# Two attention layers on one core: a second even head turned by transfers, scores of two pairs in a row, and new instruction orders

## What was changed

`MOVED` gains pair 1 of the first layer, so two of four even heads are turned by transfers, with one more split of a high part on ScalarE and of a low part on VectorE, both from SBUF. TensorE's order in the first layer puts the scores of both pairs of a half iteration together, and the turned even head later. The lists of ScalarE, VectorE, GpSimd and SyncE are put into new orders in both layers. At the start the first pair's query and key weights get transfers and a split of their own ahead of the others, and the warming matmuls are of 512 columns in float16. At the end the last odd head is turned by TensorE rather than by a transfer, with six idle matmuls behind it. The diff is cut to its core.

```diff
@@ -50,8 +50,9 @@
 ALL = 2 * GRAPHS
 FIRST_J, LAST_J = -3, ALL + 2
 PEEL = 4
-WARM_UP, WARM_AGAIN = 30, 8
-MOVED = ((3,), ())
+KEEP_BUSY = 6
+WARM_UP, WARM_AGAIN = 30, 4
+MOVED = ((1, 3), ())
 POOL_ODD = ((1, 3), (0,))
 
...
@@ -436,6 +440,14 @@
         def output_norm(g):
 
             return (x_norm, GRAPHS + 1) if g.is_number(ALL - 1) else (y_norm, g.n + 1)
+
+        def is_last_pair(g, p):
+
+            return g.is_number(ALL - 1) and p == LAYER1.pairs - 1
+
+        def turned_odd():
+
+            return score_ps[0][0][:, :].rearrange("p (q k n) -> p q k n", q=NT, k=NT)
 
         def nodes_of(array, g):
...
@@ -577,51 +590,57 @@
                 if it.layer is LAYER0:
                     for p in (0, 2):
                         if p == 2:
+                            transpose_attention(last, 1)
+                        transpose_odd(Graph(it, 0), p)
+                        if p == 2:
                             transpose_input(Graph(it, 2))
                         if p == 0:
                             if not it.fixed or it.j >= -1:
                                 load_input(Graph(it, 3))
-                        transpose_odd(Graph(it, 0), p)
+                            transpose_attention(last, 0)
+                            transpose_even(Graph(it, 0), p + 1)
+                        transpose_odd(Graph(it, 0), p + 1)
                         if p == 2:
-                            transpose_attention(last, 1)
                             transpose_even(Graph(it, 0), p + 1)
                         if p == 0:
-                            transpose_attention(last, 0)
                             load_adjacency(Graph(it, 2))
-                        transpose_odd(Graph(it, 0), p + 1)
...
             load_input(Graph(iteration_of(0), 0))
-            load_input(Graph(iteration_of(0), 1))
             for b in range(2):
                 sp.sem_inc(stored[b], DMA)
             for tile, row in ((gamma_b, gamma), (beta_b, beta)):
                 sp.dma_start(tile[:, :], row.partition_broadcast(P)).then_inc(affine_loaded, DMA)
-            for k in range(2):
-                rows = wqkv0[:, k * LAYER0.inner:(k + 1) * LAYER0.inner]
-                for e in range(ET):
-                    sp.dma_start(of_role(stage0, LAYER0, k)[:, e],
-                                 rows[e * P:(e + 1) * P].rearrange("p (r n) -> p r n", n=P)).then_inc(
-                                     qk_weights_loaded, DMA)
+            load_queries_keys(0, P, first_weights_loaded)
+            load_input(Graph(iteration_of(0), 1))
+            load_queries_keys(P, LAYER0.inner, qk_weights_loaded)
             sp.dma_start(of_values(stage0, LAYER0), wqkv0[:, 2 * LAYER0.inner:].rearrange(by_row, p=P)).then_inc(
                 v_weights_loaded, DMA)
             sp.dma_start(stage_o0, wo0.rearrange(by_row, p=P)).then_inc(out_weights_loaded, DMA)
...
@@ -751,27 +771,27 @@
                 if it.layer is LAYER0:
                     input_statistics(after_next)
                     split_attention(last, 0)
+                    add_bias(last)
+                    masks(it)
+                    odd_low(Graph(it, 0), 1)
+                    split_attention(last, 1)
                     if after_next.live and after_next.layer is LAYER0:
                         affine(after_next)
-                    odd_low(Graph(it, 0), 1)
                     finish_statistics(finished_graph(it))
                     split_input(after_next)
-                    split_attention(last, 1)
-                    masks(it)
                     odd_low(Graph(it, 0), 3)
-                    add_bias(last)
                 else:
-                    masks(it)
                     if Graph(it, -2).layer is LAYER1:
                         split_attention(Graph(it, -2), 0)
+                    split_input(after_next)
                     if last.layer is LAYER0:
                         split_attention(last, 0)
-                    split_input(after_next)
                     odd_low(Graph(it, 0), 0)
                     finish_statistics(finished_graph(it))
+                    masks(it)
+                    add_bias(last)
                     if last.layer is LAYER0:
                         split_attention(last, 1)
-                    add_bias(last)
 
             over_graphs(pool, iteration)
 
...
@@ -931,47 +957,51 @@
                 last = Graph(it, -1)
                 if it.layer is LAYER0:
                     for p in (0, 2):
-                        high_parts(it, 2 * p - 1)
                         if p == 2:
-                            split_input(Graph(it, 2))
-                        even_high(*pairs_back(it, p + 1, 2))
+                            split_attention(last, 1)
+                        if p == 0:
+                            split_attention(last, 0)
                         exponentials(Graph(it, 0), p, 0)
                         exponentials(Graph(it, 0), p, 1)
                         high_parts(it, 2 * p)
+                        split_weights(it, p)
                         odd_high(Graph(it, 0), p)
-                        if p == 2:
-                            split_attention(last, 1)
-                            finish_output(finished_graph(it), (0,))
-                        if p == 0:
-                            split_attention(last, 0)
-                        split_weights(it, p)
-                        if p == 0:
-                            norm_input(Graph(it, 2))
                         even_high(Graph(it, 0), p)
                         high_parts(it, 2 * p + 1)
                         exponentials(Graph(it, 0), p + 1, 0)
+                        if p == 2:
+                            split_input(Graph(it, 2))
+                        exponentials(Graph(it, 0), p + 1, 1)
+                        even_high(Graph(it, 0), p + 1)
                         high_parts(it, 2 * p + 2)
                         split_weights(it, p + 1)
+                        odd_high(Graph(it, 0), p + 1)
                         if p == 2:
                             moved_high(Graph(it, 0), p + 1)
+                        if p == 0:
+                            moved_high(Graph(it, 0), p + 1)
+                        high_parts(it, 2 * p + 3)
+                        if p == 0:
+                            norm_input(Graph(it, 2))
+                        if p == 2:
+                            finish_output(finished_graph(it), (0,))
                             finish_output(finished_graph(it), (1,))
-                        exponentials(Graph(it, 0), p + 1, 1)
-                        odd_high(Graph(it, 0), p + 1)
...
@@ -1174,44 +1213,47 @@
                 if it.layer is LAYER0:
                     for p in (0, 2):
                         mask_pair(Graph(it, 0), p)
-                        even_low(*pairs_back(it, p + 1, 2))
+                        low_parts(it, 2 * p - 1)
+                        mask_pair(Graph(it, 0), p + 1)
+                        low_parts(it, 2 * p)
+                        split_weights(it, p)
                         invert_sums(*pairs_back(it, p, 2))
-                        low_parts(it, 2 * p - 1)
                         normalise_pair(*pairs_back(it, p, 2))
-                        low_parts(it, 2 * p)
+                        low_parts(it, 2 * p + 1)
                         odd_low(Graph(it, 0), p)
-                        mask_pair(Graph(it, 0), p + 1)
-                        low_parts(it, 2 * p + 1)
+                        if p == (0 if it.fixed and it.j == FIRST_J else 2):
+                            input_statistics(Graph(it, 3))
+                        even_low(Graph(it, 0), p)
                         odd_low(Graph(it, 0), p + 1)
-                        even_low(Graph(it, 0), p)
+                        even_low(Graph(it, 0), p + 1)
                         invert_sums(*pairs_back(it, p + 1, 2))
                         low_parts(it, 2 * p + 2)
                         normalise_pair(*pairs_back(it, p + 1, 2))
+                        output_statistics(it, 2 * p + 2)
                         if p == 2:
                             moved_low(Graph(it, 0), p + 1)
-                        output_statistics(it, 2 * p + 2)
-                        if p == (0 if it.fixed and it.j == FIRST_J else 2):
-                            input_statistics(Graph(it, 3))
-                        split_weights(it, p)
+                        if p == 0:
+                            moved_low(Graph(it, 0), p + 1)
                         split_weights(it, p + 1)
                 else:
                     p = 0
                     if Graph(it, -1).layer is LAYER1:
+                        normalise_pair(*pairs_back(it, p + 1, 4))
                         low_parts(it, 2 * p - 2)
                         odd_low(*pairs_back(it, p + 1, 2))
                     mask_pair(Graph(it, 0), p)
                     low_parts(it, 2 * p - 1)
-                    even_low(*pairs_back(it, p + 1, 2))
```

(90 more changed lines are left out.)

28 lines of the change are left out of this document (15 added, 13 removed).

## The program it belongs to

```python
h = (x - mu) * jax.lax.rsqrt(var + LN_EPS) * gamma + beta
qkv = h @ w_qkv.T
q, k, v = jnp.split(qkv, 3, axis=-1)
...
scores = jnp.where(mask[:, None], scores * SCALE, MIN_SCORE)
probs = jax.nn.softmax(scores, axis=-1)
out = jnp.einsum('bhij,bjhd->bhid', probs, v)
return out @ w_out.T + b_out
...
x = _layernorm(x + _L0_gnn_ref(x, adj, ...), axis=-1)
x = _layernorm(x + _L1_gnn_ref(x, adj, ...), axis=-1)
```

## Where the time went without the edit

| | before |
|---|---|
| median of 3 runs | 948.5 us (948.09 to 949.95) |
| profiled execution, its time and its span | 949.48 us, 947.8 us |
| busy: PE, DVE, ACT, POOL | 96%, 92%, 88%, 76% of the span |
| mean granted TensorE clock | 0.986 |
| low half of a turned even head, from PSUM (L1121) | 684 ns each on DVE |
| low half of a moved even head, from SBUF (L1113) | 686 ns each on DVE |
| high half of the same from PSUM (L858), from SBUF (L867) | 595 ns, 637 ns each on ACT |
| landing of a turned odd head (`oddT`) | 3.1 us from its issue |

### Its profile

One profiled execution on the slowest core, in us unless ns is written; L12 is line 12 of the kernel. 1 busy time (PEld: TensorE's weight loads), 2 busy tenths in 40 slices (PEclk: granted clock), 3 DMA queues, 4 the chain that ended last, 5 costly groups with the idle time before them and its releaser, 6 DMA issues. The chain is left out here.

```text
span 947.8 us, 36994 instructions
## 1 busy us (share of the span) xinstructions
PE 907.7 (96%) x11822; PEld 717.8 (76%) x11822; DVE 869.2 (92%) x2963; ACT 835.9 (88%) x1800; POOL 720.5 (76%) x871
## 2 busy tenths in 40 slices
PE   7889999999999999999999999989999999999985
PEld 5567777777777777777777778778888888888863
DVE  4899999999999999999999999989999999999984
ACT  4788989998999899899989999888899999999973
POOL 4467777887777787778778776687788888888853
PEclk8999999999999999999999999999999999999996
DMA  7378776666666666666666676768767676767763
GB/s 200 76 126 130 127 128 134 127 132 130 134 127 136 130 133 125 135 133 130 133 130 133 125 135 125 116 124 121 145 139 151 139 151 143 148 144 146 150 122 84
DMA packets 443382, 125.53 MB, mean 132 GB/s; under 512 B 422080, under 2 KB 443072, under 8 KB 443328
## 3 DMA queue, kind: packets, MB, share of 16 engines
q1 hardware_dynamic: 443328, 124.84, 67.5%
HBM read 16.25 MB, written 8.39 MB: 26 GB/s over the span
## 5 line engine op out<-in xcount | busy, mean ns | idle before, releaser
L883 ACT ACTIVATE prob<-score_ps,low_max 128x256 f32<-128x256 f32 x768 | 312.9, 477 | 42.5 <-DVE low_max L1143 41.5
L1143 DVE CUSTOM_DVE_ANT_0 score_ps<-score_ps,mask 128x256 f32<-128x256 f32 x768 | 302.7, 457 | 19.1 <-issue 9.5
L1227 PE MATMUL work_ps<-hT,w_hi 128*128 128x256 f16 x1536 | 261.2, 274 | 4.8 <-DMA hT<-h_split 2.8
L1227 PE MATMUL work_ps<-hT,w_lo 128*128 128x256 f16 x768 | 210.5, 274 | 0.0
L690 POOL TENSOR_TENSOR attn_split<-attn,attn_split 128x512 f16<-128x512 f32 x95 | 114.4, 1204 | 70.0 <-ACT attn_split L839 69.3
L706 POOL TENSOR_TENSOR prob_split<-prob,prob_split 128x512 f16<-128x512 f32 x96 | 111.7, 1164 | 73.2 <-ACT prob_split L867 73.2
L1227 PEld LDWEIGHTS work_ps<-hT,w_hi 128*128 128x128 f16 x1536 | 143.3, 98 | 23.3 <-DVE y L1021 2.3
L1227 PE MATMUL work_ps<-wo_hi,attnT 128*128 128x256 f16 x768 | 138.6, 276 | 0.3 <-DVE qk_lo L1004 0.2
L1004 DVE SCALAR_TENSOR_TENSOR qk_lo<-work_ps,qk_hi 128x512 f16<-128x512 f32 x192 | 130.8, 681 | 8.3 <-ACT qk_hi L793 8.3
L1227 PE MATMUL work_ps<-w_hi,hT 128*128 128x512 f16 (+1 forms) x512 | 133.8, 326 | 0.0
L793 ACT ACTIVATE qk_hi<-work_ps 128x512 f16<-128x512 f32 x192 | 115.4, 602 | 10.6 <-PE work_ps L1227 10.2
(11 more groups left out here) (89 smaller groups left out, 2541.4 us busy)
## 6 DMA issues: line engine op xcount, KB each, us to landing
mid<-in_x SPq DMA_DIRECT2D x32, 256.0 KB, 2.8
out<-y_out SPq DMA_DIRECT2D x32, 256.0 KB, 2.4
adj_in<-in_adj SPq DMA_DIRECT2D x64, 64.0 KB, 2.1
oddT<-prob_split SPq DMA_TRANSPOSE x192, 3.1
attnT<-attn_split SPq DMA_TRANSPOSE x95, 3.2
mid<-in_wqkv SPq DMA_DIRECT2D x4, 256.0 KB, 6.2
hT<-h_split SPq DMA_TRANSPOSE x63, 3.1
mid<-in_wqkv SPq DMA_DIRECT2D x1, 512.0 KB, 7.8
```

The costliest lines, as they stand in the source:

```text
L883: e = nc.scalar.activation(prob[p % 2][b][:, qt, :], score_ps[p % 2][b][:, qt * NODES:(qt + 1) * NODES], ACT.Exp, bias=low_max[:, p % 2, b ...
L1143: e = nc.vector.tensor_tensor_reduce(sc, sc, mask[g.par][:, qt, :], -SCALE, BIG, ALU.add, ALU.min, low_max[:, p % 2, b, qt:qt + 1])
L1227: m = nc.tensor.matmul(dst, a, b, start=n == 0, stop=n == len(mms) - 1)
```

## Forecast, written ahead of the run

The prediction took TensorE to set the first layer's pace, with VectorE close behind and at the same bound after the change. It summed 948.5 - 17.6 (first layer) - 3.5 (ends) = 927.4 us and predicted 927.5, between 917 and 940.

## On the chip

Run time went down by 1.2%.

The kernel takes 937.2 us (936.87 to 937.3, 4 runs) where it took 948.3 us on the same chip (946.88 to 949.95, 4 runs): a ratio of 0.9878, with a 95% interval of 0.9858 to 0.9897. The profiled span fell from 947.8 to 935.5 us.

What follows compares the result with a forecast made beforehand.

Steps and rivals of the forecast that it cites:

- The ends: Program start and end: earlier first weight piece, last odd head turned on TensorE and held clock give about 3.5 us.
- The first layer's steady graph: First layer: a graph falls from 18.5 us to about 17.95 us, 0.55 us less.
- The transposes: TensorE, first layer: one more even head's four transposes go, 0.52 us a graph plus part of a 0.40 us wait.
- The seams: TensorE, first layer: two pairs' scores back to back remove four seams of about 0.1 us.
- The reason given for that bound: First layer: VectorE keeps 17.4 us, TensorE falls to some 17.4; both can't be kept full, hence about 17.95 us.
- The multiplication by 32: First layer: the 0.55 us saved a graph counts for all 32 graphs, 17.6 us less.
- The DMA share: Transfers: the added transfer lifts the share from 0.68 to perhaps 0.73, which fits.
- The second layer: Second layer: TensorE keeps its work, busy 278.2 of 280 us, so no change within 1 us.
- The strongest way to the other side: First layer: in-order queues add 0.9 us of wait a graph, giving about 956 us; slower was given 0.09.
- the two waits named: First layer: exponentials or the added turned head arrive late, 0.9 us of new wait in each graph.
- the 0.69 us of the prediction: VectorE, first layer: a low half from SBUF replaces one from PSUM at the same cost, 0.69 us each.

## Looking back

### Why the prediction was partly right

**The main cause.** The kernel fell from 948.3 to 937.2 us, its profiled span by 12.3 us, and the largest part, 9.9 us, came from the first layer's loop, where a graph takes 18.03 us instead of 18.51. TensorE's list became shorter there: it drops four transposes (0.53 us a graph over all turned heads: 3 x 0.49 to 2 x 0.47) and four seams, the about 0.1 us that pass at each change between the scores, matmuls of 64 rows, and their neighbours of 128 rows. The graph's time follows TensorE's list, though not in full: with 1.0 us of TensorE's products left out it fell to 17.64 us and the kernel to 927.5 us; with the four seams put back it rose to 18.26 us and the kernel took 943.1 us; with VectorE's low part of the second moved head nearly left out it stayed at 18.04 us. That the shorter list pays rests on new lists on the other engines that fit each other. The second moved head alone in the old lists took 960.7 us, 18.93 us a graph; the new lists with that head turned by TensorE took 999.5 us, 20.01 us a graph. The start of the program gave 4.9 us more and its end 2.0 us; other stages lost 4.6 us.

**That the total came inside the forecast range of 917 to 940 us is in part luck.** The first layer was forecast to give 17.6 us and gave 7.4 behind its first residual (-9.9 + 0.2 + 2.3), and the second layer lost 2.1 us. The ends gave 6.9 us where 3.5 were forecast; with 3.5 the kernel would have stood near 940.6 us.

**The first layer's steady graph** was forecast at 17.95 us and came at 18.03. The transposes came as forecast. The seams did too: a block of two pairs takes 1.41 us where two blocks of one took 2 x 0.76, which is 0.11 us for one exit, and the 12 query and key products ahead of scores take 1.41 us where those ahead of something else take 1.32 (344.73 to 346.05), about 0.1 us for one entry. The Trainium skill states in "TensorEngine Tiling (Array Packing)", section "Key Properties", that a change of the tiling mode drains TensorE; the scores use 64 rows and their neighbours 128, and the trace fits that, with about 0.2 us for each visit. TensorE's list was forecast to come down to some 17.4 us, with 0.55 us given back because VectorE would stand at the same bound. In the trace a new wait of 0.39 us a graph gives it back: TensorE waits for VectorE to write `qk_lo`, the low part of queries and keys. Around it the two starts are 0.66 us apart (348.45 to 349.11) where the usual distance is about 0.11, so it costs nearly 0.55 us; without it TensorE's list would take about 17.48 us.

**The reason given for that bound failed.** The prediction said that two engines would then stand at the same bound because VectorE keeps its 17.4 us. VectorE is busy more than that, 176.62 of 180 us or 17.69 us a graph, and still isn't the pace at 18.03 us: taking 0.33 us a graph from it gave nothing. TensorE's wait for VectorE went, but TensorE then waited for the odd head's transfer (2.6 us in 180) and for exponentials (0.7 us). Taking 1.0 us from TensorE gave 0.39 us. At 17.64 us VectorE was busy 177.48 of 180 us with TensorE waiting 5.6 us for it, so it is likely the next wall, which no run tested. Several chains lie within some tenths of a microsecond of each other; which of them would have to go next at 18.03 us was not tried.

**The multiplication by 32 failed.** The saving of 9.9 us came from the 21 graphs between the residuals 4 and 25 (a residual is VectorE's `y<-work_ps`, once for each graph). The first four graphs gave nothing (+0.2 us): TensorE's waits there add up to 5.8 us (67 to 144 us of the span), against 3.1 before (72 to 149 us). The last six, which the program writes out behind the loop, lost 2.3 us. Transfers land late there: for `evenT`, the turned moved head, the median from issue to landing is 4.5 us at 524 to 578 us and 3.3 us at 466 to 520 us, and TensorE waits for it and once, longer, for an odd head. The waits of PE at 524 to 612 us after the change:

```profile
PE value_ps L1414 <- DMA oddT<-prob_split: 2.4, 1, 2.4
PE value_ps L1414 <- DMA evenT<-even_split: 1.9, 3, 0.9
PE value_ps L1414 <- issue: 1.9, 4, 1.1
PE work_ps L1269 <- DVE qk_lo L1034: 1.2, 4, 0.4
```

In the old kernel PE has no such wait in this window, and the `evenT` transfers landed in 3.5 us at 524 to 578 us, and 3.1 us in the loop. Why transfers are slower behind the loop is not shown. Instructions are fetched there by DMA (9 packets in 54 us, none in the loop's window), but the old kernel fetched 7 there too and did not wait. The DMA share was forecast at 0.73; it is 0.76 in the loop and 0.87 at 524 to 578 us, though no more bytes moved there (144 against 149 GB/s).

**The second layer** was forecast within 1 us of no change and lost 2.1 us: 9.56 us a graph instead of 9.45. This is the price of its new lists: every kernel with them has 9.56 us, and the one that kept the old lists has 9.44. Its PE is now idle 1.0 of 150 us where it was not idle at all.

**The ends** were sized at 3.5 us and gave 6.9 us between them. At the start it was 4.9 us to the first residual, of which about 4 us stood at the first exponentials (23.35 instead of 27.30 us). The first projections begin at 12.82 instead of 13.64 us, and at full clock: the granted clock from 12.5 to 17.5 us is 1.00 after the change, against 0.52 before. Ahead of it TensorE's warming ran 8.3 us instead of 6.0, and the turning of the first input followed at once, where TensorE had been idle 2.4 us. The windows of the kernel after and, below, before:

```profile
12.50:17.50 5.00, 3.60 (x32) 3.02 (x33) 4.86 (x8) 4.43 (x7) 3.07 (x3) 1.00 1.13 319
```

```profile
12.50:17.50 5.00, 4.27 (x22) 2.79 (x22) 3.68 (x6) 4.45 (x8) 1.94 (x2) 0.52 1.06 304
```

No run has the old start with the new lists, so the clock, the earlier weights and the lists are not told apart. The lists count: the same start with pair 1 turned by TensorE had its first exponentials at 24.28 us and its first residual only at 75.3 us.

At the other end 2.0 us went between residuals 56 and 63, with the clock of the last 28 us at 0.79 instead of 0.72. How much of this is due to turning the last odd head on TensorE is open: the kernel with the old end and the second moved head took 56.2 us for that stretch, less than the 57.3 us with the new end, and kernels with the new end range from 56.1 to 58.0 us.

**The strongest way to the other side** was named rightly in kind: lists that don't fit put up to 2.4 us into a graph, and the moved head in the old lists made the kernel 1.3% slower. Of the two waits named, the late turned heads showed. Late exponentials played a small part: with the moved head in the old lists TensorE's waits for them were 1.0 us in 180, against 3.1 us for pairs that VectorE had yet to normalise.

### What to carry to other kernels

A change that frees the engine at the bound is worth what the lists of the other engines let through, so take the freed time and the new order as one change and test them apart only to understand them. A busy share near 98% doesn't make an engine the pace: take work from it and look at the time of a graph. Multiply a saving by the iterations that run the steady code, and look at the written-out ones by themselves.

### What the hardware showed

The low part of a moved head is a VectorE subtraction of two operands in SBUF. In the kernel before, only pair 3 was moved, and it took 0.68 us each time; it met no subtraction on GpSimd there. After the change the newly moved pair 1 takes 0.66 us in the loop. It is pair 3 that became slower: 0.81 to 0.87 us in the loop and up to 1.23 us in the written-out iterations, each time beside a subtraction on GpSimd. Pair 1 and then pair 3 of one graph, after the change:

```profile
344.22 0.66 DVE L1148 TENSOR_TENSOR even_split<-prob,even_split 128x512 f16<-128x512 f32 x1
...
353.34 0.86 DVE L1148 TENSOR_TENSOR even_split<-prob,even_split 128x512 f16<-128x512 f32 x1
```

The timeline of one of the longest, after the change:

```profile
570.60 1.16 POOL L726 TENSOR_TENSOR prob_split<-prob,prob_split 128x512 f16<-128x512 f32 x1 [0.30 <-ACT prob_split L893]
...
571.07 1.23 DVE L1148 TENSOR_TENSOR even_split<-prob,even_split 128x512 f16<-128x512 f32 x1
...
572.23 0.42 DVE L1182 CUSTOM_DVE_ANT_0 score_ps<-score_ps,mask 128x256 f32<-128x256 f32 x1
```

GpSimd's subtraction ends at 571.76 us, and VectorE's, started at 571.07, ends 0.54 us after that. The Trainium skill says in "SBUF — State Buffer", section "Who interferes with whom", that a VectorE instruction with two SBUF inputs contends with a GpSimd instruction that reads SBUF, and that the order of issue decides which one is blocked. For these subtractions the trace agrees: VectorE's instruction is 0.57 us longer with an overlap of 0.69 us, and the one below 0.20 us longer with an overlap of 0.31 us. It goes the other way too: where GpSimd issues second, its small addition `x_stats_vpe` takes 0.64 us instead of 0.20.

```profile
209.10 0.86 DVE L1148 TENSOR_TENSOR even_split<-prob,even_split 128x512 f16<-128x512 f32 x1
```

```profile
208.25 1.16 POOL L726 TENSOR_TENSOR prob_split<-prob,prob_split 128x512 f16<-128x512 f32 x1 [0.26 <-ACT prob_split L893]
209.37 0.64 POOL L669 TENSOR_TENSOR x_stats_vpe<-x_stats_mv,eps_t 128x2 f32<-128x2 f32 x1
```

It does not hold for each GpSimd step that reads SBUF. GpSimd's conversion of the mask, which has one input, ran across the whole of a VectorE subtraction of two SBUF operands, and that took 0.68 us, as it does alone; in all 61 cases in which the two overlapped it took 0.68 us. One of them:

```profile
303.92 1.94 POOL L737 TENSOR_SCALAR mask<-adj_in 128x512 f32<-128x512 uint8 x1
```

```profile
304.88 0.68 DVE L1168 TENSOR_TENSOR prob_split<-prob,prob_split 128x512 f16<-128x512 f32 x1
```

So the subtraction that the change adds costs no more than the 0.69 us of the prediction. What the prediction left out is the neighbour: the new lists put pair 3's subtraction behind GpSimd's, and the mean of the two moved heads is 0.75 us at 300 to 480 us.
